# A new static order for VectorE, TensorE and ScalarE between the last scan and the next norm

## What was changed

Only the order of calls in `attend` is changed, on three engines; no call is added or removed, and GpSimd's list is untouched. On VectorE the first token mix of the second half (`mix_keys(seq, 1, 1)`) moves ahead of four score products, the softmax steps and the linear attention's small steps move among the value products, the two `residual` calls come one after the other, and `moments(nxt, 1, xs, 0)` moves ahead of the last `values`. On TensorE the order follows, with `spread_weight` moved ahead of `low`, `accumulate` and `out_tokens` in several places. On ScalarE `scores_out(nxt, 1)` moves ahead of the copies of `fkv`. The core of the diff, with hunks of ScalarE, VectorE and TensorE in that order:

```diff
@@ ScalarE
-                    high_part(nxt, 0)
+                    scores_out(nxt, 1)
                     fkv_out(nxt, 0)
                     fkv_out(nxt, 1)
+                    high_part(nxt, 0)
                     middle_part(nxt, 0)
                     fkv_out(nxt, 2)
-                    scores_out(nxt, 1)
...
                     softmax_exp(nxt, 1)
+                    high_part(nxt, 1)
                     low_out(nxt, 0)
-                    high_part(nxt, 1)
+                    middle_part(nxt, 1)
                     low_out(nxt, 1)
-                    middle_part(nxt, 1)
                     low_out(nxt, 2)
+                    low_out(nxt, 3)
                     evacuate_w3T(nxt, 1, 0)
                     evacuate_w3T(nxt, 1, 1)
-                    low_out(nxt, 3)
@@ VectorE
                     last_product(seq)
-                if ahead:
-                    score(nxt, 0)
-                if ffn:
                     scaled_y(seq, 0)
                     scaled_y(seq, 1)
                     gated_y(seq, 0)
                 if ahead:
+                    score(nxt, 0)
                     score(nxt, 1)
-                    score(nxt, 2)
                 if ffn:
                     gated_y(seq, 1)
                     scaled_y(seq, 2)
                     scaled_y(seq, 3)
+                if ahead:
+                    score(nxt, 2)
+                if ffn:
                     gated_y(seq, 2)
+                if ahead:
+                    score(nxt, 3)
+                if ffn:
                     gated_y(seq, 3)
-                if ahead:
-                    score(nxt, 3)
-                if ffn:
                     residual(seq, 2, 0, wout_psum, WOUT_BANK[0])
...
                     score(nxt, 9)
+                    elu(nxt, 0)
+                if ffn:
+                    mix_keys(seq, 1, 1)
+                if ahead:
                     score(nxt, 10)
                     score(nxt, 11)
                     score(nxt, 12)
+                if ffn:
+                    mix_gates(seq, 1, 1)
+                if ahead:
                     score(nxt, 13)
-                if ffn:
-                    mix_keys(seq, 1, 1)
+                    soft_max(nxt, 0)
...
                     values(nxt, 0, 0)
                     values(nxt, 0, 1)
+                    soft_norm(nxt, 1)
+                    values(nxt, 0, 2)
                     low_state(nxt)
-                    values(nxt, 0, 2)
-                    soft_norm(nxt, 1)
+                    values(nxt, 0, 3)
                     low_z(nxt)
-                    values(nxt, 0, 3)
                     values(nxt, 0, 4)
                     soft_rest(nxt, 1)
                     values(nxt, 0, 5)
                     values(nxt, 0, 6)
+                    soft_last(nxt, 1)
                     values(nxt, 0, 7)
-                    soft_last(nxt, 1)
                     values(nxt, 0, 8)
...
                     values(nxt, 1, 5)
+                    values(nxt, 1, 6)
                     residual(nxt, 0, 0, wo_psum, 2)
-                    values(nxt, 1, 6)
+                    residual(nxt, 0, 1, wo_psum, 3)
                     values(nxt, 1, 7)
                     values(nxt, 1, 8)
-                    residual(nxt, 0, 1, wo_psum, 3)
                     values(nxt, 1, 9)
                     values(nxt, 1, 10)
+                    moments(nxt, 1, xs, 0)
                     values(nxt, 1, 11)
-                    moments(nxt, 1, xs, 0)
                     shift_of(nxt, 1, 0)
                     mix_keys(nxt, 0, 0)
@@ TensorE
...
+                    spread_weight(nxt, 0, 3)
                     low_z(nxt)
-                    tap(nxt, 0, 2, 0)
-                    spread_weight(nxt, 0, 3)
                     spread_weight(nxt, 0, 4)
+                    spread_weight(nxt, 0, 5)
                     low(nxt, 0)
                     accumulate(nxt, 0, 0, 0)
                     low(nxt, 1)
-                    tap(nxt, 0, 2, 1)
-                    spread_weight(nxt, 0, 5)
                     spread_weight(nxt, 0, 6)
+                    accumulate(nxt, 0, 0, 1)
                     low(nxt, 2)
...
                     out_tokens(nxt, 0)
                     spread_weight(nxt, 1, 6)
+                    out_tokens(nxt, 1)
+                    spread_weight(nxt, 1, 7)
                     accumulate(nxt, 1, 0, 0)
+                    spread_weight(nxt, 1, 8)
                     accumulate(nxt, 1, 0, 1)
...
```

More of the change, by code:

```diff
@@ L932, in attend @@
                     relu_part(nxt, 3)
-                    high_part(nxt, 0)
+                    scores_out(nxt, 1)
                     fkv_out(nxt, 0)
                     fkv_out(nxt, 1)
+                    high_part(nxt, 0)
                     middle_part(nxt, 0)
                     fkv_out(nxt, 2)
-                    scores_out(nxt, 1)
                     fkv_out(nxt, 3)
                     fkv_out(nxt, 4)
+                    evacuate_w3T(nxt, 0, 0)
                     fkv_out(nxt, 5)
@@ L943, in attend @@
                     fkv_out(nxt, 7)
-                    evacuate_w3T(nxt, 0, 0)
                     evacuate_w3T(nxt, 0, 1)
                     softmax_exp(nxt, 1)
+                    high_part(nxt, 1)
                     low_out(nxt, 0)
-                    high_part(nxt, 1)
+                    middle_part(nxt, 1)
                     low_out(nxt, 1)
-                    middle_part(nxt, 1)
                     low_out(nxt, 2)
+                    low_out(nxt, 3)
                     evacuate_w3T(nxt, 1, 0)
                     evacuate_w3T(nxt, 1, 1)
-                    low_out(nxt, 3)
                     sums_to_channels(nxt, 0)
@@ L1347, in attend @@
                     scaled_y(seq, 3)
+                if ahead:
+                    score(nxt, 2)
+                if ffn:
                     gated_y(seq, 2)
-                    gated_y(seq, 3)
                 if ahead:
@@ L1352, in attend @@
                 if ffn:
+                    gated_y(seq, 3)
                     residual(seq, 2, 0, wout_psum, WOUT_BANK[0])
@@ L1376, in attend @@
                     score(nxt, 12)
-                    score(nxt, 13)
-                if ffn:
-                    mix_keys(seq, 1, 1)
-                if ahead:
-                    score(nxt, 14)
                 if ffn:
@@ L1384, in attend @@
                 if ahead:
-                    score(nxt, 15)
-                    elu(nxt, 0)
-                    score(nxt, 16)
+                    score(nxt, 13)
                     soft_max(nxt, 0)
-                    score(nxt, 17)
-                    score(nxt, 18)
                 if ffn:
@@ L1393, in attend @@
                 if ahead:
+                    score(nxt, 14)
+                    score(nxt, 15)
                     elu(nxt, 1)
-                    soft_norm(nxt, 0)
                 if ffn:
@@ L1398, in attend @@
                 if ahead:
+                    score(nxt, 16)
+                    score(nxt, 17)
+                    score(nxt, 18)
                     score(nxt, 19)
+                    score(nxt, 20)
+                    soft_norm(nxt, 0)
                 if ffn:
                     ffn_out(seq, 1, 2)
-                if ahead:
-                    score(nxt, 20)
-                    soft_rest(nxt, 0)
-                if ffn:
                     ffn_out(seq, 1, 3)
@@ L1408, in attend @@
                     dve.memset(fkv[:, :, :, 2 * P:2 * P + 1], 1.0)
+                    soft_rest(nxt, 0)
+                    elu(nxt, 2)
                     soft_last(nxt, 0)
-                    elu(nxt, 2)
                     soft_max(nxt, 1)
@@ L1878, in attend @@
                     project_y(seq, 0, 2)
-                    project_y(seq, 1, 2)
-                    project_y(seq, 0, 3)
                 if ahead:
@@ L1883, in attend @@
                 if ffn:
+                    project_y(seq, 1, 2)
+                    project_y(seq, 0, 3)
                     project_y(seq, 1, 3)
@@ L1891, in attend @@
                     ffn_gate(seq, 1, 0)
+                    ffn_gate(seq, 1, 1)
                 if ahead:
@@ L1894, in attend @@
                 if ffn:
-                    ffn_gate(seq, 1, 1)
+                    ffn_output(seq, 1, 0)
                 if ahead:
                     scores_to_tokens(nxt, 0)
+                if ffn:
+                    ffn_keys(seq, 1, 1)
+                    ffn_gate(seq, 1, 2)
+                    ffn_output(seq, 1, 1)
+                    ffn_gate(seq, 1, 3)
+                if ahead:
                     scores(nxt, SCORE_GROUPS[3])
                 if ffn:
[L1900 to L1904, removed]
                     ffn_output(seq, 1, 2)
@@ L1909, in attend @@
                     tap(nxt, 0, 0, 0)
+                    scores(nxt, SCORE_GROUPS[4])
                 if ffn:
@@ L1912, in attend @@
                 if ahead:
-                    scores(nxt, SCORE_GROUPS[4])
+                    scores(nxt, SCORE_GROUPS[5])
```

(57 more changed lines are left out.)

## What the kernel has to compute

```python
x = x + attn_a(layernorm(x))   # Wqkv; softmax over 11 shifted keys per head; 7-tap convolution of v; linear attention; Wo
x = x + ffn(layernorm(x))      # token shift mix, sigmoid(xr @ W_r) * (relu(xk @ W_k)**2 @ W_v)
x = x + attn_b(layernorm(x))   # projections, cos/sin features, decayed running sums over time, silu, W_out
x = x + ffn(layernorm(x))

# attn_a, per head (s tokens, offsets 0, 1, 2, 4, ..., 512):
sc = einsum('bhsd,bhskd->bhsk', qh, kh[:, :, pos - offset]) / sqrt(d)
tele = einsum('bhsk,bhskd->bhsd', softmax(sc), vh[:, :, pos - offset])
low = einsum('bhsd,bhde->bhse', fq, fk^T v) / (einsum('bhsd,bhd->bhs', fq, fk.sum(2)) + 1e-06)
h = tele + conv(v) + low
```

## The kernel as it stood

| | before |
|---|---|
| median of 3 runs | 2272.56 us (2270.11 to 2278.34) |
| profiled execution, its own time | 2266.32 us |
| span of the profile | 2264.5 us |
| VectorE busy | 1948.0 us (86%) |
| TensorE matmul busy | 1911.2 us (84%) |
| ScalarE busy | 1207.5 us (53%) |
| GpSimd busy | 975.2 us (43%) |

### Profiler output for the unedited kernel

The page is one execution under the profiler, slowest core; times in us unless marked ns, Lnnn a source line. Parts: engine busy times, 40 slices in busy tenths (PEclk is TensorE's granted clock), DMA queues, the critical chain, the costliest instruction groups (busy, mean ns, idle before and its releaser), DMA issues. The chain is left out here.

```text
span 2264.5 us, 23378 instructions
## 1 busy us (share of the span) xinstructions
PE 1911.2 (84%) x7184; PEld 931.5 (41%) x7184; DVE 1948.0 (86%) x2538; ACT 1207.5 (53%) x1732; POOL 975.2 (43%) x526
## 2 busy tenths in 40 slices
PE   5797888878988788987898878997889888899757
PEld 2353245532545225452354423544235442455214
DVE  2988999689996999959998699977999779997896
ACT  4226853278423884248741486416854268532773
POOL 2342933239242490516705176141850419423381
PEclk9999999999999999999999999999999999999889
DMA  3002000020000300003000120002100021000200
GB/s 111 1 19 56 19 1 19 20 62 13 1 19 20 65 10 1 19 20 75 1 19 1 41 54 0 20 1 66 28 0 20 20 47 28 1 19 1 59 15 19
DMA packets 35149, 57.19 MB, mean 25 GB/s; under 512 B 7184, under 2 KB 25872, under 8 KB 35024
## 3 DMA queue, kind: packets, MB, share of 16 engines
q1 hardware_dynamic: 35024, 55.55, 9.8%
HBM read 13.59 MB, written 8.39 MB: 10 GB/s over the span
## 5 line engine op out<-in xcount | busy, mean ns | idle before, releaser
L619 POOL TENSOR_TENSOR arena<-arena 128x1024 f32<-128x1024 f32 x200 | 467.9, 2363 | 287.1 <-DVE arena L1308 264.6
L602 POOL TENSOR_TENSOR arena<-arena 128x1024 f32<-128x1024 f32 x96 | 230.4, 2403 | 472.8 <-DVE arena L1155 368.6
L1308 DVE TENSOR_TENSOR_SCAN arena<-PS,arena 128x1024 f32<-128x1024 f32 x144 | 321.3, 2272 | 4.5 <-issue 3.8
L1750 PE MATMUL PS<-arena,phasesum 128*32 128x512 f32 x832 | 315.8, 651 | 5.8 <-ACT arena L802 3.5
L664 ACT ACTIVATE h<-xs,neg_mr,rstd 128x256 f32<-128x256 f32 x192 | 99.7, 590 | 332.4 <-DVE neg_mr L1026 332.4
L1040 DVE TENSOR_TENSOR arena<-arena 128x1024 f32<-128x1024 f32 x168 | 204.1, 1254 | 33.1 <-ACT log_time L895 32.2
L1566 PE MATMUL PS<-arena,wqkv 128*128 128x512 f32 x384 | 192.8, 635 | 24.7 <-ACT arena L705 22.7
L820 ACT ACTIVATE PS<-arena,theta 128x1024 int32<-128x1024 f32 x128 | 142.8, 1116 | 101.1 <-DVE arena L1248 57.1
L583 POOL TENSOR_TENSOR veps<-mv,eps 128x4 f32<-128x4 f32 x48 | 22.1, 460 | 362.7 <-DVE mv L997 362.7
L1533 PE MATMUL PS<-hT,w_in_q 128*128 128x512 f32 x256 | 137.2, 680 | 43.4 <-ACT arena L830 43.4
L1750 PEld LDWEIGHTS PS<-arena,phasesum 128*32 128x32 f32 x832 | 70.2, 118 | 200.7 <-issue 179.4
(11 more groups left out here) (187 smaller groups left out, 3894.7 us busy)
## 6 DMA issues: line engine op xcount, KB each, us to landing
arena<-arena SPq DMA_DIRECT2D x256, 128.0 KB, 2.4
x_in<-in_x_dram SPq DMA_DIRECT2D x8, 1024.0 KB, 5.0
out_dram<-arena SPq DMA_DIRECT2D x8, 1024.0 KB, 4.4
wqkv<-in_Wqkv_dram SPq DMA_DIRECT2D x1, 768.0 KB, 6.8
kernelof<-const_kernelof_dram SPq DMA_DIRECT2D x1, 512.0 KB, 6.2
xs<-in_W_in_q_dram SPq DMA_DIRECT2D x1, 512.0 KB, 8.0
mask<-const_mask_dram SPq DMA_DIRECT2D x1, 384.0 KB, 6.1
arena<-const_spread_dram SPq DMA_DIRECT2D x1, 384.0 KB, 6.2
```

Source lines behind the costliest of these rows:

```text
L602: pool.tensor_tensor(prods[:, u % NPROD], prods[:, u % NPROD], prods[:, (u - 1) % NPROD], ALU.add)\
L619: pool.tensor_tensor(g[:, part], g[:, part], qpT[:, q], ALU.mult).then_inc(done, 1)
L1308: dve.tensor_tensor_scan(g[:, a], flat, trig_ring[n % 3][:, a], 0.0, ALU.mult, ALU.add)\
L1750: mm = pe.matmul(PS[a:a + 32, 6 + hf], phasesum[:], num_ring[n % NNUM][:, part, HALF * hf:HALF * hf + HALF], start=(mh == 0 and part == 0) ...
```

## Measured

New time over old: 1.0051, so slower.

| | before | after |
|---|---|---|
| median | 2272.91 us (2269.41 to 2278.34, 6 runs) | 2284.29 us (2282.93 to 2287.47, 6 runs) |
| ratio to before | 1 | 1.0051, 95% interval 1.0036 to 1.0065 |
| profiled execution, its own time | 2266.32 us | 2282.93 us |
| span of the profile | 2264.5 us | 2281.1 us |
| VectorE busy | 1948.0 us | 1959.0 us |

The change made the kernel 11.4 us slower.

A forecast was written before the change was run, and what follows sets the result against it. VectorE was taken as the bound: 3.3 to 4 us a pass from closed waits, less 1 to 1.5 us new stretching, leaves about 2.5 us; eight calls make 20 us, giving 2253 us, range 2230 to 2274 us.

The forecast's parts named there:

- three gaps and a smaller wait: VectorE waits at the second W_out residual, after soft_rest, at the norm's shift and before the second softmax; 3.3 to 4 us a pass.
- The gap ahead of the shift of the next norm: The norm's shift waits 1.41 us for GpSimd's rstd; with moments ahead of the last values that is hidden.
- the premise that VectorE bounds this whole stretch: Where the change acts VectorE bounds the kernel, busy 114.83 of 133 us; TensorE is busy 119.45 us with overlapping matmuls.
- The gap of 1.31 us behind `soft_rest`: Values after soft_rest wait 1.31 us for a spread weight; placing that weight ahead of `low` should close the gap.
- the wait ahead of the second softmax: Wait before the second softmax becomes smaller, counted with the three gaps in 3.3 to 4 us a pass.
- The 0.58 us wait of the second W_out residual: Second W_out residual waits 0.58 us for TensorE; earlier y scaling and W_out products should close it.
- new stretching of 1 to 1.5 us a pass: soft_last and the last own_add come sooner after GpSimd's adds and stretch, losing 1 to 1.5 us.
- Both old standstills: 128x32 and 128x96 operations, stretched to 2.34 and 2.32 us beside GpSimd's add, stay; about 4.2 us a pass lost.
- The other side that the prediction named: Later mix_gates starves VectorE before the values, adds stretch more; 3 us a pass lost, about 2295 us; slower chance 0.12.

## Looking back

### Why the prediction was wrong

The prediction was 2253 us, 0.9% faster; the kernel became 0.51% slower, 2284.29 us.

**The main cause.** The change moved one small VectorE operation, the last rest of the softmax weights (`soft_last`, 128x384, SBUF to SBUF), one value product earlier, into a pair of back-to-back GpSimd adds (5.02 us). There it stands still until the pair ends and takes 2.63 us in place of 0.76 or 1.54 us (2.51 us against 1.20 us in the mean of seven passes). With that one line put back the changed kernel took 2272.49 us, 0.9988 of before; with that one line alone moved, the kernel before took 2284.58 us, 1.0051 of before, as slow as with the whole change. With all else as it stands, the line is needed for the slowdown and enough for it. About 14 us hang on it in the changed kernel, 1.8 us in each of eight passes. It is the adds that make the place dear: with them cut to 8 columns, the stretch in which the line stands, from the softmax step ahead of it to VectorE's next own addition, took 8.35 us in the new order and 8.44 us in the old. Late products can have other reasons too: with `soft_last` early but the linear attention's small VectorE steps in their old places, it took 0.55 us and the kernel was still at 1.0039 of before, because a product waited 2.70 us for TensorE.

**The step that failed: three gaps and a smaller wait, closed, were to be worth 3.3 to 4 us a pass.** They were worth about 0.2 to 0.3 us a pass, and that is not clear of noise. With the adds cut to 8 columns in both kernels (the sums of the other columns left out), so that the standstills play no part, the new order was only 1.75 us faster in all (2226.02 against 2227.77 us), and with full adds and `soft_last` in its old place it took 0.9988 of before (0.9976 to 1.0001). Of the 31 us between forecast and result this term is some 25 to 30 us by estimate, from 3.3 to 4 us in eight passes less the 1.75 us.

- The gap ahead of the shift of the next norm (1.41 us, closed by moving its statistics ahead of the last value product) was not on the path: with this move alone the kernel took 0.9999 of before, and the wait came back in full ahead of the token mix. That mix waits for transposes that come after TensorE's last sums, and TensorE had no break there. In the changed kernel, where TensorE's list differs too, 0.58 us of it was left at the token mix (9.14 us from the third `own_add` to the mix, 9.72 us before). So the premise that VectorE bounds this whole stretch does not hold at its end, where TensorE does. The row of the next wait (3.62 us for ScalarE's copy) stood right behind in the trace and was not followed to its releaser.
- The gap of 1.31 us behind `soft_rest`, the softmax step ahead of `soft_last`, was read from one pass and taken for all. In the kernel before it is there in three of seven passes (1.09, 1.31 and 1.08 us); in the other four `soft_last` stretched to 1.54 us instead. From `soft_rest` to the first `own_add` a pass with the gap took 9.6 to 9.8 us and one without it 9.4 us, so the gap cost 0.2 to 0.4 us in three passes.
- The stretch ahead of the value products did become shorter, by 1.26 us in the mean of seven passes; 0.67 us of it is the wait ahead of the second softmax. The 0.58 us wait of the second W_out residual was there in three of seven passes before and in two after. But 0.90 us went back between the first product and `soft_rest`, where `low_z`, a step of the linear attention, now waits 0.70 us for TensorE. And even with the adds cut the linear attention's product waited 0.91 us where it waited 0.45 us in the old order, because TensorE's new list has two items ahead of the sum that it needs.

**The smaller part, a term that was mis-sized: new stretching of 1 to 1.5 us a pass.** The place was named rightly (`soft_last`, and the last `own_add`, VectorE's own addition of two value products, closer to the adds), and the stretching of `soft_last` itself was about as forecast, 1.3 us in the mean of seven passes. But only the operations' own stretching was counted, and the line cost 1.8 us a pass. The standstill goes on: the next value product is late, and the first of the three `own_add`s falls deeper into the next pair of adds (2.52 us where it took 1.92 us). In five of seven passes TensorE, after 1.86 to 2.21 us without work, also runs eight matmuls in 2.25 to 2.81 us that took 1.95 us (in the pass read its granted clock was 0.62 there), and the linear attention's product waits 1.20 to 1.31 us. In the other two passes the idle time was 1.60 and 1.15 us, the matmuls took 1.89 us and the product waited 0.28 us. The last `own_add`, which the prediction named, took 1.33 us in place of 1.23 us and hardly mattered.

**What held.** Both old standstills, of a 128x96 and a 128x32 operation beside GpSimd adds, stayed, as was said: 2.30 and 2.13 us after, 2.32 and 2.34 us before. The other side that the prediction named had two halves. Its first, that a later `mix_gates` makes TensorE starve VectorE before the values, was a misreading of the lists: the gate mix of the second half stands further behind the key mix, but both are earlier than before (37.87 us after the last scan in the pass read, 39.86 us before), and the stretch up to the values became shorter. Its second half, adds that stretch more, is what happened.

**What stays open.** The scan stage, which the change does not touch, is 0.66 us longer per pass in the profile after, and 0.4 to 1 us longer in the profiles of all experiments, also of the kernel in which only the norm's statistics moved and which took 0.9999 of before. That points to the one profile of before, whose execution was 6.6 us shorter than the median of its kernel, and not to the change, but it is not shown. In the one run with the linear attention's small VectorE steps put back, TensorE's new list stood in the way, so how much of the 0.90 us is theirs is not settled.

### What to carry to other kernels

Where VectorE and GpSimd work side by side, place VectorE's operations on two SBUF inputs by the times of GpSimd's instructions, not by their own length: a 0.55 us operation cost 2.1 us on the spot and delayed what followed. Before a gap is counted as a gain, follow the next wait behind it to its releaser; if another engine works there without a break, closing the gap moves the wait. Read a gap in all passes of a loop before it is multiplied by their number.

### What the runs showed of the hardware

While a 2.4 us GpSimd add ran on SBUF buffers, VectorE operations with two SBUF inputs stood still until it ended (0.26 us became 2.32 us, 0.55 us became 2.63 us, 1.23 us became 2.52 us), while those with one input in PSUM kept their time: a 128x1024 product with one input in PSUM took 1.23 us in the middle of an add. A 128x32 operation with one SBUF input and a factor per partition from PSUM stood still as well (0.23 us became 2.34 us). GpSimd waits in its turn: the pair of adds that begins while another such operation (`soft_rest`) runs took 5.02 us, the next pair 4.78 us. Cutting the adds to 8 columns took some 46 us off the kernel before, an upper bound for all these standstills together. The Trainium skill, page "SBUF — State Buffer", section "SBUF: two separate sides", says that the two engines share one pair of ports which is held for a whole instruction, so that the other "fully blocks". These rows agree.

TensorE's granted clock fell to near the lower of its two levels after some of its idle stretches: to 0.55 over the 3.8 us that follow 4.0 us without work, to 0.62 over 4.5 us that begin 1.6 us after a stretch of 1.8 us without work, and in the kernel before to 0.57 over the 4.0 us that follow 2.7 us without work. It did not fall after each: in the kernel before it stayed at 1.00 over the 3.0 us that follow 2.0 us without work. Where it falls, a standstill on VectorE is dearer than it looks: in the second of these stretches eight matmuls that took 1.95 us in the kernel before took 2.81 us.
